# A graph-attention layer on one core: loops written out, x turned before it is normalised, and the first piece of x issued on one queue

## Chip, cores and metric

One core of a Trainium2 chip. The metric is device time in microseconds (us) for one execution, the median of several runs. Engines are called as the profile calls them: PE (TensorE) with its weight loads PEld, DVE (VectorE), ACT (ScalarE), POOL (GpSimd), SP (SyncE). ACTq and SPq are the DMA queues that ACT and SP issue to.

## What is computed

The reference, with N = 8192 rows, 512 features, 64 attention features and 1024 hidden units, cut to what matters:

```python
h = layernorm(x, ln1_g, ln1_b)                  # x: 8192 x 512
Wh = h @ W                                      # 8192 x 64
f_src, f_dst = Wh @ a[:64], Wh @ a[64:]
e = leaky_relu(f_src[:, None] + f_dst[None, :], 0.2)
att = softmax(where(adj > 0, e, -9e15), axis=1) # adj: 8192 x 8192 int32
x = x + (att @ Wh) @ fc_w.T + fc_b
h2 = layernorm(x, ln2_g, ln2_b)
return x + gelu(h2 @ fc1_w.T + fc1_b) @ fc2_w.T + fc2_b
```

## The kernel before, in words

The program has one stream of instructions for each engine, written by hand; the engines meet only at semaphores. It runs in three stages.

**The x stage.** x is taken in 16 pieces of 1 MB (512 rows, as 128 partitions with 4 groups k = 0 to 3 of 512 features). Four buffers `xin[0..3]` hold them; two of these are the slots of `adj_ring`, one is `xrows`, one is `work`, and the profile names them so. SP issues quarters 0 and 1 of a piece and ACT quarters 2 and 3 (`load_xin`, lines 265 and 448). For each piece DVE takes the row statistics (`stats`, lines 861 to 872), POOL turns the variance into 1/sqrt (`inverse_of`, lines 410 to 420), and then x is normalised in place: DVE does groups 0 and 1 (`normalise`, line 898), ACT groups 2 and 3 (line 479). PE turns each normalised group with four transposes into `turn` (line 673), ACT copies it to `xT` (`move_xT`, line 472), and PE multiplies it with the 66 columns of `wx` (`project_x`, line 659): W and the two products W·a, scaled by ln1_g. The row `crow`, made with ln1_b by the matmuls of line 651, is added by DVE in `keep_wh` (lines 901 to 909), which fills `whs`, `s_tab` and `d_tab`. On PE the transposes of group k are followed by the projection of group k-1. When group 3 of a piece is turned (`x_turned`), SP and ACT reload its buffer with the piece four further on. Pieces 0 to 3 are written out on every engine; the others run in `Fori` loops, whose wait values live in registers (`in_register`).

The constants W, a and the four layer-norm vectors (`lnc`) go through SP's queue, behind the first two quarters of piece 0 and ahead of those of pieces 1 to 3 (lines 272 to 278). DVE's preparation of `wx` waits for all of them (line 876).

**The tables.** When the last piece is projected, SP stores `s_tab` to DRAM and reads it back turned (lines 291 to 303), and DVE and ACT make the factors `uv`.

**The attention.** adj comes in 16 blocks n of 512 rows, each in 16 pieces of 1 MB. ACT turns int32 into bytes (line 524), DVE transposes (line 987), ACT and DVE make signs (lines 535 and 997), DVE makes masks (lines 1011 and 1013), and PE sums with them (`attend`, lines 712 and 714). The feed-forward part of earlier blocks (`fc1` lines 756 to 758, `fc2` lines 767 to 769) is placed between the attention's matmuls, slot j by slot j (`slot`, line 786). Blocks 0 and 1 are written out; PE's loop (line 822) covers n = 2 to 15, the loops of the other engines (lines 382, 626, 1205) n = 2 to 14, and POOL's loop (line 441) all 16. At slot 0 of a block PE starts with `fc1` (line 756); the instruction ahead of it is the last `fc2` matmul of slot 15 (line 769).

Of the kernel before, what the change touches and what calls it, by code (L numbers as in the profile page):

```python
# [24 lines left out]
F32 = mybir.dt.float32  # L25
# [39 lines left out]
def in_register(eng, value):  # L65

    return value if isinstance(value, int) else eng.snap(value)


def gat_layer(nc, x, adj, W, a, fc_wT, fc_b, ln1_g, ln1_b, ln2_g, ln2_b, fc1_wT, fc1_b, fc2_wT, fc2_b, out):  # L70
# [21 lines left out]
    def act_chunks(n, b):  # L92


        return range(3 if isinstance(n, int) and n == 0 else 1 if b in (3, 4, 5) else 2, 4)
# [6 lines left out]
    with ExitStack() as ctx:  # L102
# [33 lines left out]
        s_tab = sb("s_tab", [P, NT], F32)  # L136
        d_tab = sb("d_tab", [P, NT], F32)
# [9 lines left out]
        shift = sb("shift", [P, 2, 4], F32)  # L147
# [4 lines left out]
        minus = sb("minus", [P, 4], F32)  # L152
# [8 lines left out]

        whs = edges[:, :, :].bitcast(F32).rearrange("p a b -> p (a b)").rearrange("p (t f) -> p t f", f=F)
# [37 lines left out]
        aggr_begun = sem("aggr_begun")  # L200
# [4 lines left out]
        xhat_done = sem("xhat_done")  # L205
        xhat_act = sem("xhat_act")
# [21 lines left out]
        signs_begun = sem("signs_begun")  # L228
        dve_signs = sem("dve_signs")
        mask_step = sem("mask_step")  # L230
        masks_taken = sem("masks_taken")
# [32 lines left out]
        def _(sp):  # L264
            def load_xin(b, u, quarters=(0, 1)):

                for q in quarters:
# [69 lines left out]
            def ahead(n, j, last=False):  # L337

                if not (last and j >= 8):
                    due = in_register(sp, 16 * n + (j + 9 - RING))  # L340
                    sp.wait_ge(bytes_ready, due)
                    load_piece(n + (j + 8) // 16, (j + 8) % 16)
                if j == 4 and not last:
                    made = in_register(sp, 32 * n + 2)
# [15 lines left out]
            def iteration(n, first=False, last=False):  # L360

                for j in range(16):
                    ahead(n, j, last)
                    if j == 2 and not first:
                        due = in_register(sp, 2 * n - 3)
                        sp.wait_ge(out_added, due)
                        store(n - 2, 0)
                    if j == 6:
                        due = in_register(sp, 4 * n - 2)
                        sp.wait_ge(x1_done, due)  # L370
                        load_x(n - 1, 1)
                    if j == 10 and not first:
                        due = in_register(sp, 2 * n - 2)
                        sp.wait_ge(out_added, due)
                        store(n - 2, 1)
                    if j == 13:
                        due = in_register(sp, 4 * n)
# [4 lines left out]
            with sp.Fori(2, NB - 1) as n:  # L382
# [18 lines left out]
        def _(pool):  # L401
            pool.memset(mhalf[:], -0.5)
            pool.memset(eps[:], EPS)
            pool.memset(minus[:], -1.0)
# [19 lines left out]
            with pool.Fori(1, NBL // 2) as i:  # L424
# [16 lines left out]
            with pool.Fori(0, NB) as m:  # L441
# [5 lines left out]
        def _(act):  # L447
            def load_xin(b, u):

                for q in (2, 3):  # L450
# [12 lines left out]
            for u in range(4):  # L463
# [26 lines left out]
            with act.Fori(1, 3) as i:  # L490
# [9 lines left out]
            act.activation(u_tab[:, :, 0], d_tab[:], ACT.Exp, bias=dmax[:, 2:3])  # L500
            act.activation(u_tab[:, :, 1], d_tab[:], ACT.Exp, scale=SLOPE, bias=dmax[:, 3:4]).then_inc(exps_done, 1)
# [9 lines left out]
            def load_next(n, i, last=False):  # L511

                if not (last and i + RING >= 16):
                    done = in_register(act, 16 * n + (i + 1))
# [3 lines left out]
            def to_bytes(n, i):  # L518
# [3 lines left out]
                if not (isinstance(n, int) and n * 16 + i < BYTES):  # L522
# [4 lines left out]
            def take_signs(n, b):  # L527
# [3 lines left out]
                if not (isinstance(n, int) and 16 * n + b < CR):  # L531
                    act.wait_ge(masks_used, 16 * n + (b + 1 - CR))
                    act.sem_inc(signs_begun, 1)
# [92 lines left out]
            with act.Fori(2, NB - 1) as n:  # L626
# [21 lines left out]
        def _(pe):  # L648
            pe.wait_ge(prep_step, 6)
            for c in range(KC):  # L650
                mm = pe.matmul(rowp[:, 0, 0:66], b1rep[:, c, :], wx[:, c, :], start=(c == 0), stop=(c == KC - 1))
            mm.then_inc(prep_sums, 1)
            pe.wait_ge(prep_step, 11)
# [10 lines left out]
            def piece(b, u, before):  # L664

                for k in range(4):
                    if k < 2:
                        pe.wait_ge(xhat_done, 2 * b + (k + 1))
                    else:
                        pe.wait_ge(xhat_act, 2 * b + (k - 1))  # L670
                    for c in range(KC):
                        at = 512 * k + P * c
                        mm = pe.transpose(turn[:, k % 2, P * c:P * c + P], xin[u][:, at:at + P], ident[:])  # L673
                    mm.then_inc(x_turned, 1)
# [8 lines left out]
            piece(0, 0, False)  # L683
            for u in range(1, 4):
                piece(u, u, True)
            with pe.Fori(1, 4) as i:
                for u in range(4):
                    piece(4 * i + u, u, True)
# [11 lines left out]
            def attend(n, b):  # L700

                pe.wait_ge(mask_step, 32 * n + (2 * b + 2))
                pe.sem_inc(masks_taken, 1)
                if isinstance(n, int) and n == 0:
                    pe.wait_ge(uv_rest, 6 * (b // 4) + 6)
                for s in range(SUB):
                    if b == 0 and not (isinstance(n, int) and n == 0):
                        pe.wait_ge(evac_step, EV * n + (s + 1 - EV))
                        pe.sem_inc(masks_taken, 1)
# [8 lines left out]
            def turn_h(m, to=turn[:, 1, :]):  # L718
                pe.wait_ge(evac_step, EV * m + EV)
                if not (isinstance(m, int) and m == 0):  # L720
# [27 lines left out]
            def fc1(m, p, h, to=turn[:, 0, :], free=0):  # L748
# [3 lines left out]
                if not (isinstance(m, int) and m == 0 and p == 0 and h == 0):  # L752
# [8 lines left out]
            def fc2(m, p, h):  # L761
                pe.wait_ge(m_ready, 16 * m + (8 * p + h + 1))
                if h == 0 and not (isinstance(m, int) and m == 0 and p == 0):
# [58 lines left out]
            with pe.Fori(2, NB) as n:  # L822
# [36 lines left out]
        def _(dve):  # L859

            def stats(b, i, u):
# [6 lines left out]
                dve.sem_inc(aggr_begun, 1)  # L868
# [25 lines left out]
            def normalise(b, u):  # L894
                dve.wait_ge(rstd_ready, b + 1)
                for k in range(2):
                    xt = xin[u][:, D * k:D * k + D]
                    dve.tensor_scalar(xt, xt, mv[:, u % 2, k, 0:1], rstd[:, u % 2, k:k + 1], ALU.subtract, ALU.mult)\
                       .then_inc(xhat_done, 1)

            def keep_wh(b, u):

                dve.wait_ge(wh_done, b + 1)
# [376 lines left out]
```

## Time and profile before

| what | us |
|---|---|
| median of three runs | 1764.29 (1758.52, 1765.44, 1764.29) |
| the profiled execution | 1754.84 |
| its span, from first to last instruction | 1752.9 |
| PE busy in the span | 1627.2 |
| DVE busy | 1282.6 |
| ACT busy | 1200.5 |

All times inside the kernel are read from the one profiled execution, in us from the start of its span. In a timeline a row is a start, a duration, an engine and a line; the bracket at its end says how long the engine had stood still and what it waited for. Matmuls overlap each other in the pipeline, so their spacing is read from one start to the next.

### The profile page before, as it was taken

What the parts mean: (1) busy time and instruction counts of PE and PEld (TensorE: products, weight loads), DVE (VectorE), ACT (ScalarE), POOL (GpSimd) and SP (SyncE); (2) the same over time, 40 slices, a digit from 0 to 9 for tenths busy, and PEclk for the clock granted to TensorE, in tenths of its full rate; (3) what the DMA queues carried; (4) which work ended last, traced back from release to release, by engine and by line L of the source; (5) the groups of instructions that cost most, each with busy time, mean ns of one, the idle gap of its engine ahead of it and who ended that gap; (6) DMA issues with size and microseconds to landing.
All of it is one profiled execution on the core that took longest, in us unless ns stands there. A gap on an engine that the chain in (4) does not pass through costs nothing.

```text
span 1752.9 us, 40014 instructions
## 1 busy us (share of the span) xinstructions
PE 1627.2 (93%) x14105; PEld 1494.4 (85%) x14105; DVE 1282.6 (73%) x2429; ACT 1200.5 (68%) x1524; POOL 78.3 (4%) x202
## 2 busy tenths in 40 slices
PE   4882768999999999999999999999999999999998
PEld 4872657998999989899989899898999998989977
DVE  5757778877777777778777777777777877777553
ACT  3656668777777777777777677777777777777322
POOL 2210000000000000000000000000000000000000
PEclk9995889999999999999999999999999999999999
DMA  7738999897988888797979788787879787988110
GB/s 171 174 88 188 248 232 264 195 212 192 221 201 203 207 198 204 198 216 183 211 192 217 191 221 200 201 212 197 200 204 212 185 212 189 219 205 201 34 37 24
DMA packets 176793, 331.22 MB, mean 189 GB/s; under 512 B 22400, under 2 KB 22592, under 8 KB 174528
## 3 DMA queue, kind: packets, MB, share of 16 engines
q1 hardware_dynamic: 101312, 185.65, 42.4%
q10 hardware_dynamic: 75264, 142.64, 34.5%
q8 instruction: 140, 2.29, 0.6%
q14 instruction: 77, 0.63, 0.2%
HBM read 311.41 MB, written 16.81 MB: 187 GB/s over the span
## 4 chain that ended last, share of the span: by engine, by line
PE 84%; DMA 7%; ACT 3%; issue 3%; DVE 2%; ACTq 1%; SPq 0%; DVEq 0%
PE acc L712 18%; PE acc L714 18%; PE turn L756 7%; PE turn L758 7%; PE turn L757 7%; PE rowp L767 7%; PE rowp L768 7%; PE rowp L769 6%; DMA adj_ring<-in_adj 5%; PE rowp L659 2%; PE turn L745 1%; PE turn L673 1%; PE turn L735 1%; ACT byte_ring L524 1%; PE turn L736 1%
## 5 line engine op out<-in xcount | busy, mean ns | idle before, releaser
L712 PE MATMUL acc<-uv,edges 128*128 128x195 bf16 x4096 | 741.0, 250 | 56.5 <-DVE edges L1013 47.8
L714 PE MATMUL acc<-uv,signs 128*128 128x195 bf16 x4096 | 739.0, 251 | 0.0
L524 ACT ACTIVATE byte_ring<-adj_ring 128x2048 int8<-128x2048 int32 x256 | 486.2, 1900 | 77.2 <-DMA adj_ring<-in_adj 38.3
L712 PEld LDWEIGHTS acc<-uv,edges 128*128 128x128 fp8e4 x4096 | 407.4, 99 | 117.9 <-issue 116.8
L535 ACT ACTIVATE signs<-srows,d_tab 128x512 int8 (+1 forms) x541 | 428.3, 868 | 37.1 <-issue 32.6
L714 PEld LDWEIGHTS acc<-uv,signs 128*128 128x128 fp8e4 x4096 | 405.3, 99 | 1.0
L584 ACT ACTIVATE m_f<-turn,c 128x256 f32<-128x256 f32 x256 | 121.1, 473 | 346.3 <-PE turn L758 346.2
L756 PE MATMUL turn<-h2h,w1h 128*128 128x256 f32 x1024 | 303.6, 296 | 16.2 <-issue 13.4
L758 PE MATMUL turn<-h2h,w1l 128*128 128x256 f32 x1024 | 289.2, 282 | 0.0
L757 PE MATMUL turn<-h2l,w1h 128*128 128x256 f32 x1024 | 287.5, 281 | 0.0
L997 DVE TENSOR_SCALAR signs<-srows,nd_tab 128x512 uint8 (+1 forms) x483 | 221.8, 512 | 36.4 <-PE acc L714 36.3
L1116 DVE TENSOR_TENSOR m_l<-m_f,m_h 128x256 fp32r<-128x256 f32 x256 | 107.7, 421 | 173.4 <-ACT m_h L585 172.6
L756 PEld LDWEIGHTS turn<-h2h,w1h 128*128 128x128 f32 x1024 | 193.0, 188 | 25.7 <-issue 18.9
L767 PE MATMUL rowp<-w2h,m_h 128*128 128x512 f32 x512 | 200.5, 392 | 1.2 <-DVE m_l L1116 1.1
L768 PE MATMUL rowp<-w2l,m_h 128*128 128x512 f32 x512 | 201.0, 393 | 0.0
L769 PE MATMUL rowp<-w2h,m_l 128*128 128x512 f32 x512 | 200.7, 392 | 0.0
L757 PEld LDWEIGHTS turn<-h2l,w1h 128*128 128x128 f32 x1024 | 193.4, 189 | 3.4
L758 PEld LDWEIGHTS turn<-h2h,w1l 128*128 128x128 f32 x1024 | 192.8, 188 | 0.0
L1013 DVE SCALAR_TENSOR_TENSOR edges<-edges,signs 128x512 uint32<-128x512 uint32 x256 | 177.1, 692 | 8.8
L987 DVE STREAM_TRANSPOSE edges<-byte_ring 128x512 uint32<-128x512 uint32 x256 | 173.6, 696 | 12.3 <-ACT byte_ring L524 11.7
L1011 DVE SCALAR_TENSOR_TENSOR signs<-edges,signs 128x512 uint32<-128x512 uint32 x256 | 171.2, 669 | 2.4
L585 ACT ACTIVATE m_h<-turn,c 128x256 fp32r<-128x256 f32 x256 | 119.8, 468 | 0.0
(124 smaller groups left out, 1416.7 us busy)
## 6 DMA issues: line engine op xcount, KB each, us to landing
adj_ring<-in_adj ACTq DMA_DIRECT2D x512, 256.0 KB, 4.9
adj_ring<-in_adj SPq DMA_DIRECT2D x512, 256.0 KB, 4.1
xnext<-in_x SPq DMA_DIRECT2D x32, 512.0 KB, 5.2
out_rows<-xrows SPq DMA_DIRECT2D x32, 512.0 KB, 6.1
adj_ring<-in_x ACTq DMA_DIRECT2D x16, 256.0 KB, 5.4
adj_ring<-in_x SPq DMA_DIRECT2D x16, 256.0 KB, 5.2
srows<-f_src_rows SPq DMA_DIRECT2D x16, 256.0 KB, 5.8
xrows<-in_fc_wT SPq DMA_DIRECT2D x16, 256.0 KB, 8.7
```

The lines of the kernel that those rows point to most:

```text
L524: act.activation(byte_ring[:, at, :].bitcast(I8), adj_ring[:, slot, :], ACT.Sign, scale=-1.0, bias=0.5)\
L535: last = act.activation(sbi[:, b % CR, :, k], srows[:, n % 2, :], ACT.Sign, bias=d_tab[:, 4 * b + k:4 * b + k + 1])
L712: pe.matmul(acc[:, s, 0:PART], eb[:, (b // 4) % 2, b % 4, P * s:P * s + P, k], uv[:, c, 0:PART], start=(c == 0), stop=(c == NT - 1), skip_ ...
L714: mm = pe.matmul(acc[:, s, PART:2 * PART], sbm[:, b % CR, P * s:P * s + P, k], uv[:, c, PART:2 * PART], start=False, stop=(c == NT - 1), s ...
L756: pe.matmul(to[:, 0:256], w, h2h[:, p, c, :], start=(c == 0), stop=False)
L757: pe.matmul(to[:, 0:256], w, h2l[:, p, c, :], start=False, stop=False)
L758: mm = pe.matmul(to[:, 0:256], wl, h2h[:, p, c, :], start=False, stop=(c == KC - 1))
L767: pe.matmul(rowp[:, t, :], hi, w2h[:, h, :], start=(h == 0), stop=False)
L768: pe.matmul(rowp[:, t, :], hi, w2l[:, h, :], start=False, stop=False)
L769: mm = pe.matmul(rowp[:, t, :], lo, w2h[:, h, :], start=False, stop=(h == HC - 1))
L997: last = dve.tensor_scalar(sbu[:, b % CR, :, k], srows[:, n % 2, :], nd_tab[:, 4 * b + k:4 * b + k + 1], float(EDGE_BYTE), ALU.is_lt, ALU. ...
L1013: dve.scalar_tensor_tensor(e, e, EDGE_WORD, sg, ALU.bitwise_and, ALU.bitwise_xor).then_inc(mask_step, 1)
```

## The change

Every `Fori` loop on every engine becomes a Python loop, so each iteration has its own instructions and its wait values are constants; the register helper and the extra semaphore increments beside some waits (`masks_taken`, `aggr_begun`, `signs_begun`) go. In the x stage PE transposes x itself as soon as a piece has landed. The mean is taken out by subtracting from each column of `wx` its own mean over the 512 features, made by a second set of matmuls against ones and one DVE instruction; the factor 1/sqrt(var) is applied to the projected 264 columns in `keep_wh`. The two normalising instructions of DVE and of ACT for each piece are gone, and two of POOL's four. `keep_wh(b)` now stands behind `stats(b + 2)` in the same step instead of one step later, and works in three instructions: scale, add to `whs`, add to both tables at once. PE turns groups 0 and 1 of piece 0 ahead of the matmuls for the sums of the weights. ACT's queue issues all four quarters of piece 0; SP's queue begins with the constants.

```diff
         @block.sync
-            def load_xin(b, u, quarters=(0, 1)):
+            def load_xin(b, u):
...
-            load_xin(0, 0)
             sp.dma_start(wraw, W.rearrange("(c p) f -> p c f", p=P)).then_inc(const_landed, 16)
...
-            with sp.Fori(1, 4) as i:
+            for i in range(1, 4):
                 for u in range(4):
-                    used = in_register(sp, 16 * i + (4 * u - 12))
+                    used = 16 * i + (4 * u - 12)
...
         @block.gpsimd
                 pool.wait_ge(stats_done, b + 1)
                 if used:
-                    pool.wait_ge(xhat_act, 2 * b - 2)
-                pool.tensor_tensor(rstd[:, s, :], mv[:, s, :, 1], eps[:], ALU.add)
-                pool.tensor_tensor(shift[:, s, :], mv[:, s, :, 0], minus[:], ALU.mult).then_inc(var_step, 1)
-                pool.wait_ge(var_step, 2 * b + 1)
-                pool.tensor_tensor(rstd[:, s, :], rstd[:, s, :], mhalf[:], ALU.pow).then_inc(var_step, 1)
-                pool.wait_ge(var_step, 2 * b + 2)
-                pool.tensor_tensor(shift[:, s, :], shift[:, s, :], rstd[:, s, :], ALU.mult).then_inc(rstd_ready, 1)
+                    pool.wait_ge(wh_ready, b - 1)
+                pool.tensor_tensor(rstd[:, s, :], mv[:, s, :, 1], eps[:], ALU.add).then_inc(var_step, 1)
+                pool.wait_ge(var_step, b + 1)
+                pool.tensor_tensor(rstd[:, s, :], rstd[:, s, :], mhalf[:], ALU.pow).then_inc(rstd_ready, 1)
...
         @block.scalar
-            for u in range(4):
+            load_xin(0, 0, quarters=(0, 2, 1, 3))
+            for u in range(1, 4):
                 load_xin(u, u)
...
             def piece(b, u, first=False, more=True):
-                act.wait_ge(rstd_ready, b + 1)
-                for k in (2, 3):
-                    xt = xin[u][:, D * k:D * k + D]
-                    act.activation(xt, xt, ACT.Identity, scale=rstd[:, u % 2, k:k + 1], bias=shift[:, u % 2, k:k + 1])\
-                       .then_inc(xhat_act, 1)
-                if first:
-                    act.wait_ge(prep_sums, 1)
                 for k in range(4):
+                    if first and k == 3:
+                        act.wait_ge(prep_sums, 1)
                     move_xT(b, k)
                 if more:
                     load_xin(b + 4, u)
...
-                    act.sem_inc(signs_begun, 1)
...
         @block.tensor
+            def weight_sums():
+                pe.wait_ge(prep_step, 6)
+                for c in range(KC):
+                    mm = pe.matmul(rowp[:, 0, 0:66], b1rep[:, c, :], wx[:, c, :], start=(c == 0), stop=(c == KC - 1))
+                mm.then_inc(prep_sums, 1)
+                pe.wait_ge(prep_step, 11)
+                for c in range(KC):
+                    mm = pe.matmul(rowp[:, 1, 0:66], ones[:], wx[:, c, :], start=(c == 0), stop=(c == KC - 1))
+                mm.then_inc(prep_sums, 1)
+                pe.wait_ge(prep_step, 12)
...
+            def piece(b, u, landed):
+                pe.wait_ge(xin_landed[u], landed)
                 for k in range(4):
-                    if k < 2:
-                        pe.wait_ge(xhat_done, 2 * b + (k + 1))
-                    else:
-                        pe.wait_ge(xhat_act, 2 * b + (k - 1))
...
+                    if k == 3:
+                        pe.wait_ge(stats_step, b + 1)
+                    turn_x(b, u, k)
                     if k:
                         project_x(b, u, k - 1)
-                    elif before:
+                    else:
                         project_x(b - 1, u - 1, 3)
-                if before:
-                    pe.wait_ge(wh_ready, b)
+                    if k == 0:
+                        pe.wait_ge(wh_ready, b - 1)
...
+            pe.wait_ge(const_made, 2)
+            pe.wait_ge(xin_landed[0], 64)
+            turn_x(0, 0, 0)
+            turn_x(0, 0, 1)
+            weight_sums()
+            project_x(0, 0, 0)
...
-                pe.sem_inc(masks_taken, 1)
...
-            with pe.Fori(2, NB) as n:
+            for n in range(2, NB):
                 for j in range(16):
                     slot(n, j)
...
         @block.vector
-                dve.sem_inc(aggr_begun, 1)
+                if not (b < 2):
+                    dve.wait_ge(rstd_ready, b - 1)
...
+            dve.wait_ge(prep_sums, 2)
+            prep.wait()
+            prep.did(dve.scalar_tensor_tensor(wx, rowp[:, 1, 0:66].unsqueeze(1).to_broadcast([P, KC, F + 2]), -1.0 / D, wx,
+                                              ALU.mult, ALU.add))
...
-            def normalise(b, u):
...
+            def keep_wh(b, u):
+                dve.wait_ge(rstd_ready, b + 1)
                 dve.wait_ge(wh_done, b + 1)
                 got = rowp[:, u % 2, 0:264].rearrange("p (k f) -> p k f", k=4)
-                dve.tensor_tensor(whs[:, bass.ds(4 * b, 4), :], got[:, :, 0:F],
+                dve.tensor_tensor(wh_scaled[:, u % 2], got, rstd[:, u % 2, :].unsqueeze(2).to_broadcast([P, 4, F + 2]), ALU.mult)\
+                   .then_inc(wh_step, 1)
+                dve.wait_ge(wh_step, b + 1)
+                dve.tensor_tensor(whs[:, bass.ds(4 * b, 4), :], wh_scaled[:, u % 2, :, 0:F],
                                   crow[:, 0:F].unsqueeze(1).to_broadcast([P, 4, F]), ALU.add)
...
+                dve.tensor_tensor(sd_tab[:, :, bass.ds(4 * b, 4)].rearrange("p v t -> p t v"), wh_scaled[:, u % 2, :, F:F + 2],
+                                  crow[:, F:F + 2].unsqueeze(1).to_broadcast([P, 4, 2]), ALU.add).then_inc(wh_ready, 1)
...
+            stats(1, 0, 1)
+            split_fc()
             for u in range(4):
-                normalise(u, u)
...
                 stats(u + 2, (u + 2) // 4, (u + 2) % 4)
-                if u:
-                    keep_wh(u - 1, u - 1)
+                keep_wh(u, u)
```

The remaining `Fori` loops (ACT, DVE, SP, POOL and the second ones of each) are written out in the same way, and `split_fc` stays behind `stats(1)`.

## Rows read from the trace of the kernel before

**Rows 1.** The page: busy time, share of the span and instructions of each engine.

```profile
PE 1627.2 (93%) x14105; PEld 1494.4 (85%) x14105; DVE 1282.6 (73%) x2429; ACT 1200.5 (68%) x1524; POOL 78.3 (4%) x202
```

**Rows 2.** The page: chain of work that ended last, share by engine.

```profile
PE 84%; DMA 7%; ACT 3%; issue 3%; DVE 2%; ACTq 1%; SPq 0%; DVEq 0%
```

**Rows 3.** Windows: length; busy PE, PEld, DVE, ACT, POOL; granted clock, DMA share, GB/s.

```profile
20.00:24.00 4.00, 2.36 (x10) 2.20 (x11) 1.93 (x9) 0.00 (x0) 0.00 (x0) 1.00 1.02 246
...
80.00:92.00 12.00, 10.54 (x96) 10.07 (x95) 8.19 (x26) 7.37 (x12) 3.49 (x8) 1.00 0.73 175
...
411.00:506.00 95.00, 93.93 (x830) 86.42 (x829) 72.29 (x134) 69.94 (x89) 2.96 (x8) 1.00 0.84 203
```

**Rows 4.** Waits in 296 to 1660: in total us, times, longest us.

```profile
PE turn L756 <- issue: 13.4, 13, 1.2
```

**Rows 5.** Timeline, entry to PE's loop, from block 1 to 2.

```profile
336.61 0.39 PE L769 MATMUL rowp<-w2h,m_l 128*128 128x512 f32 x1
336.83 0.28 PE L756 MATMUL turn<-h2h,w1h 128*128 128x256 f32 x1
```

**Rows 6.** Timeline, inside PE's loop, from block 2 to 3.

```profile
430.42 0.39 PE L769 MATMUL rowp<-w2h,m_l 128*128 128x512 f32 x1
...
431.87 0.38 PE L756 MATMUL turn<-h2h,w1h 128*128 128x256 f32 x1 [1.07 <-issue]
```

**Rows 7.** Timeline of the x stage, 80 to 93.5.

```profile
83.17 0.60 PE L673 MATMUL turn<-ident,adj_ring 128*128 128x128 f32 x4
...
84.45 0.61 PE L673 MATMUL turn<-ident,adj_ring 128*128 128x128 f32 x4
...
85.25 0.83 SPq L268 DMA_DIRECT2D adj_ring<-in_x  x2
...
85.61 2.47 DVE L865 BATCH_NORM_STATS2 stat<-adj_ring 128x6 f32<-128x512 f32 x4 [1.58 <-DMA adj_ring<-in_x]
...
88.23 0.38 DVE L870 BATCH_NORM_AGGREGATE mv<-stat 128x2 f32<-128x6 f32 x4 [0.15 <-DVE stat L865]
...
91.97 1.88 DVE L865 BATCH_NORM_STATS2 stat<-adj_ring 128x6 f32<-128x512 f32 x3 [1.61 <-DMA adj_ring<-in_x]
```

**Rows 8.** Timeline of the start, 0 to 34.

```profile
17.16 0.29 DVE L879 COPY m_f<-srows 128x256 f32<-128x256 f32 x1 [6.48 <-DMA lnc<-in_ln_b]
...
20.12 1.97 PE L651 MATMUL rowp<-m_f,signs 128*128 128x66 f32 x8 [20.12 <-DVE signs L887]
...
22.27 0.73 DVE L893 TENSOR_SCALAR m_f<-m_f,lnc 128x66 f32<-128x66 f32 x4
...
25.45 1.97 PE L659 MATMUL rowp<-m_f,signs 128*128 128x66 f32 x8
...
30.53 1.00 PE L659 MATMUL rowp<-m_f,signs 128*128 128x66 f32 x8
...
31.59 0.66 PE L673 MATMUL turn<-ident,adj_ring 128*128 128x128 f32 x4
```

**Rows 9.** Timeline, end of the x stage, 112 to 135.

```profile
115.59 0.60 PE L673 MATMUL turn<-ident,work 128*128 128x128 f32 x4
...
120.15 1.96 PE L659 MATMUL rowp<-m_f,signs 128*128 128x66 f32 x16
...
122.15 0.42 DVE L905 TENSOR_TENSOR edges<-rowp,srows 128x256 f32<-128x256 f32 x1 [4.39 <-PE rowp L659]
...
122.86 1.94 SPq L293 DMA_DIRECT2D f_src_rows<-s_tab  x4
```

**Rows 10.** Groups by line: busy us, mean ns, idle before.

```profile
L905 DVE TENSOR_TENSOR edges<-rowp,srows 128x256 f32<-128x256 f32 (+1 forms) x16 | 6.8, 425 | 12.8 <-PE rowp L659 11.4 <-DVE mv L870 1.3
```

**Rows 11.** DMA issues in 0 to 30: KB each, median us to landing.

```profile
work<-in_x ACTq DMA_DIRECT2D x2, 256.0 KB, 10.9
...
lnc<-in_ln_b SPq DMA_DIRECT2D x2, 2.0 KB, 12.7
```

**Rows 12.** The page: DMA queue of instructions, packets, MB, share of 16 engines.

```profile
q8 instruction: 140, 2.29, 0.6%
```

More of the change, by code:

```diff
@@ L92, in act_chunks @@
     def act_chunks(n, b):
-        return range(3 if isinstance(n, int) and n == 0 else 1 if b in (3, 4, 5) else 2, 4)
+        return range(3 if n == 0 else 1 if b in (3, 4, 5) else 2, 4)
     EV = 14
@@ L264, in _ @@
         def _(sp):
-            def load_xin(b, u, quarters=(0, 1)):
-                for q in quarters:
+            def load_xin(b, u):
+                for q in (0, 1):
                     sp.dma_start(xin[u][Q * q:Q * q + Q, :],
@@ L381, in _ @@
             iteration(1, first=True)
-            with sp.Fori(2, NB - 1) as n:
+            for n in range(2, NB - 1):
                 iteration(n)
@@ L439, in layer_norm @@
                         .then_inc(rstd2_ready, 1)
-            with pool.Fori(0, NB) as m:
+            for m in range(NB):
                 layer_norm(m, 0)
@@ L447, in _, with load_xin @@
         def _(act):
-            def load_xin(b, u):
-                for q in (2, 3):
+            def load_xin(b, u, quarters=(2, 3)):
+                for q in quarters:
                     act.dma_start(xin[u][Q * q:Q * q + Q, :],
@@ L489, in _ @@
                 piece(u, u, first=(u == 0))
-            with act.Fori(1, 3) as i:
+            for i in range(1, 3):
                 for u in range(4):
@@ L513, in load_next @@
                 if not (last and i + RING >= 16):
[L514 removed]
+                    done = 16 * n + (i + 1)
                     act.wait_ge(bytes_ready, done)
@@ L521, in to_bytes @@
                 act.wait_ge(piece_landed[slot], 64 * (8 * n + (i // RING + 1)))
-                if not (isinstance(n, int) and n * 16 + i < BYTES):
+                if not (n * 16 + i < BYTES):
                     act.wait_ge(turned, 16 * n + (i + 1 - BYTES))
@@ L530, in take_signs @@
                     act.wait_ge(srow_landed, 16 * n + 16)
-                if not (isinstance(n, int) and 16 * n + b < CR):
+                if not (16 * n + b < CR):
                     act.wait_ge(masks_used, 16 * n + (b + 1 - CR))
-                    act.sem_inc(signs_begun, 1)
                 for k in act_chunks(n, b):
@@ L625, in _ @@
                 slot(1, j, halves=1)
-            with act.Fori(2, NB - 1) as n:
+            for n in range(2, NB - 1):
                 for j in range(16):
@@ L648, in _, with turn_x @@
         def _(pe):
[L649 to L653, printed above, removed]
+            def turn_x(b, u, k):
+                for c in range(KC):
+                    at = 512 * k + P * c
+                    mm = pe.transpose(turn[:, k % 2, P * c:P * c + P], xin[u][:, at:at + P], ident[:])
+                mm.then_inc(x_turned, 1)
+            def weight_sums():
[4 more added lines that the diff above has]
+                pe.wait_ge(prep_step, 11)
+                for c in range(KC):
+                    mm = pe.matmul(rowp[:, 1, 0:66], ones[:], wx[:, c, :], start=(c == 0), stop=(c == KC - 1))
+                mm.then_inc(prep_sums, 1)
+                pe.wait_ge(prep_step, 12)
             def project_x(b, u, k):
@@ L719, in turn_h @@
                 pe.wait_ge(evac_step, EV * m + EV)
-                if not (isinstance(m, int) and m == 0):
+                if not (m == 0):
                     pe.wait_ge(h2l_ready, 4 * m)
@@ L751, in fc1 @@
                     pe.wait_ge(h2l_ready, 4 * m + (2 * p + 2))
-                if not (isinstance(m, int) and m == 0 and p == 0 and h == 0):
+                if not (m == 0 and p == 0 and h == 0):
                     pe.wait_ge(gelu_done, 16 * m + (8 * p + h - free))
@@ L762, in fc2 @@
                 pe.wait_ge(m_ready, 16 * m + (8 * p + h + 1))
-                if h == 0 and not (isinstance(m, int) and m == 0 and p == 0):
+                if h == 0 and not (m == 0 and p == 0):
                     pe.wait_ge(out_added, 2 * m + p)
@@ L981, in turn_piece @@
                 dve.wait_ge(bytes_ready, 16 * n + (i + 1))
-                if i % SUB == 0 and not (isinstance(n, int) and 16 * n + 4 * st < 8):
+                if i % SUB == 0 and not (16 * n + 4 * st < 8):
                     dve.wait_ge(masks_used, 16 * n + (4 * st - 4))
@@ L990, in own_signs @@
             def own_signs(n, b):
-                if not (isinstance(n, int) and 16 * n + b < CR):
+                if not (16 * n + b < CR):
                     dve.wait_ge(masks_used, 16 * n + (b + 1 - CR))
@@ L1089, in add_attention @@
                     dve.wait_ge(x_biased, 2 * m + (p + 1))
-                    if not (isinstance(m, int) and m == 0):
+                    if not (m == 0):
                         dve.wait_ge(stored[p], 16 * m)
-                        dve.sem_inc(aggr_begun, 1)
                 dve.wait_ge(fc_done, at)
@@ L1204, in _ @@
                 slot(1, j, halves=1)
-            with dve.Fori(2, NB - 1) as n:
+            for n in range(2, NB - 1):
                 for j in range(16):
```

81 lines of the change are left out of this document (28 added, 53 removed).

## The prediction

> **What bounds the kernel now.** I began with busy times: PE works in 93% of the span, DVE and ACT in about 70% [rows 1]. The chain that ended last gives the same engine, 84% PE with 7% DMA and 3% "issue" [rows 2]. An average over stages can mislead, so the windows come next [rows 3]. Around 411 to 506, one block of the attention, PE is busy 93.9 of 95 us while DVE has 23 us to spare and ACT 25. Around 80 to 92, in the x stage, PE is busy 10.5 of 12 and the DMA share is only 0.73 at 175 GB/s, where the start of the kernel moves 246 GB/s with all engines full: neither is at its limit, so a chain of waits sets the pace there. The change touches both places, and I work them out apart.
>
> **Part 1: the written-out loops, in the attention.** Over the whole steady stretch PE's own waits are one row: 13 waits of 13.4 us in total ahead of line 756, for nothing but "issue" [rows 4]. These are the 13 turns from one iteration of PE's loop to the next (it runs 14 times). The trace holds the comparison that I want. At the entry to the loop, from written-out block 1 to block 2, the same two matmuls follow each other in 336.83 - 336.61 = 0.22 us [rows 5]. Inside the loop they stand 431.87 - 430.42 = 1.45 us apart [rows 6], a loss of 1.23 where the row calls 1.07 idle; the rest is the pipeline draining. So a turn costs the idle time plus 0.16, on average 13.4/13 + 0.16 = 1.19 us, and 13 of them 15.5. I add 0.5 for the slower restart of the pipeline behind each gap together and take **16 us**; the ends are 13.4 (idle alone) and 18. This is on the path, since PE waits for nothing else there. What is late next? At the entry to block 2, with no gap, the trace shows no later wait of PE, though DVE and ACT had just come through the same slot. The loops of DVE, ACT, SP and POOL have turns too, but work behind PE; I cost their removal, and that of the semaphore increments and register values, at nothing. If PE's cover were gone they would be worth a few us each way, because DVE and ACT have more than 20 us of slack in each block.
>
> **Part 2: the x stage.** Today the pace comes from a loop of waits. A buffer is reloaded when its last group is turned (85.25), DVE can take its statistics only when it lands (91.97, after standing still for 1.61), and behind these 3.0 us of statistics, in DVE's order, stands the normalising of an earlier piece, for which PE and ACT then wait [rows 7]. Between the first transposes of piece 1 (31.59, [rows 8]) and of piece 15 (115.59, [rows 9]) lie 84.0 us, 6.00 a piece.
>
> After the change nothing stands between landing and PE. What each engine then needs for a piece:
> - PE: unhindered, one group (four transposes and eight projection passes) follows the next in 84.45 - 83.17 = 1.28 us [rows 7], so 5.13 a piece.
> - DVE: statistics from 85.61 to 88.61, 3.0, with some 0.15 behind them; then `keep_wh`: a scaling of 264 columns and an addition of 256, each priced as line 905 at 0.425 [rows 10], and a small addition and a wait, together 0.3. That is 4.3, against 5.13.
> - ACT: four copies remain, and it loses two normalising instructions; it has its two DMA issues as before. It ends well inside 5.13.
> - DMA: 1.05 MB in 5.13 us asks for 204 GB/s, under the 246 of the start. A reload takes 6.7 us from issue to the start of the statistics and is now wanted by PE only three pieces later, 15 us. DVE comes to it in its order some 8.2 us after the buffer was free (the last projection of its own piece ends about 2.0 later, one group and a half; that of the next piece 5.13 after it; then 1.15 of `keep_wh`), so it has landed. The statistics must be done before the piece's last transposes (they share the buffer's release); they are, by a piece and a half.
> - POOL has two instructions less, and two pieces of time.
>
> So PE sets the pace, and 14 pieces save 14 x (6.00 - 5.13) = 12.2 us, the last piece another 0.2. The new waits of PE (for the landing, for the statistics at group 3, for `keep_wh` two pieces back) are met early by this table; if they were not, everything behind them on PE would wait as it does today.
>
> **Part 3: the start.** The constants release DVE at 17.16; the sums of the weights run on PE from 20.12 to 22.1, and `wx` is scaled by 23.0 [rows 8]. New behind that: eight matmuls of the same form, 2.0 us, and one DVE instruction of 264 columns, 0.45, with some latency: the first projection can start at 25.6. It started at 25.45 before, because the normalising and two groups of transposes lay there; these now run at about 8, when piece 0 has landed. So the start costs +0.15. PE's projections here take 1.97 us for eight where they take 1.00 from 30.5 on; the granted clock reads 1.00, the 2.4 GHz level, in the row for 20 to 24 [rows 3], where the eight passes of line 651 are as slow, so the row does not explain it and I keep the old times. If PE came to speed sooner, 1.5 us would be gained.
>
> Do the constants land earlier, without two quarters of x ahead of them on SP's queue? The small vectors, 2 KB each, took 12.7 us to land, longer than the last 256 KB of x on ACT's queue with 10.9 [rows 11]: issued at about the same time, they land behind the other queue's x. That queue now carries two quarters more and SP's two fewer, so the bytes ahead are the same and I take no gain. The bounds are a loss of 1 us and a gain of 4, which is the time in which the two quarters would move.
>
> The Trainium skill, "DMA: Bandwidth & Descriptors", section on queues, rings and completion order, says that each DMA engine takes turns between the queues packet by packet. By this rule the constants, first in their queue, would not wait for the other queue to empty and would come some 4 us sooner, and the sum would be 4 us lower. The landing of the vectors behind the x of the other queue speaks against it.
>
> **Part 4: the end of the x stage.** Before, from the first instruction of the last `keep_wh` (122.15) to SP's store 0.71 us passed [rows 9]; with scaling, wait, addition and table 1.15: +0.45. The tables and the first two blocks, where adj's transfers set the pace, then move as a whole.
>
> **Sum.** -16 - 12.4 + 0.15 + 0.45 = -28 us. The profiled execution (1754.84, span 1752.9) would become 1727. It was 9.5 below the median of the runs, 1764.29; I put the same saving on the median and predict **1736**. A measurement of this kernel can tell about 0.5%, 9 us, from no change.
>
> **The rivals.**
> - *The written-out code is fetched too late* (the slower side). A program without loops must bring each instruction once, and PE could stop wherever the next part of the code has not come. Its place is PE's stream in the attention, its price by the turns of today 1.19 us for each stop. The instruction queue moved 140 packets in the old run [rows 12], about ten for each iteration; if each cost a stop, the kernel would be slower by 140 x 1.19 - 28 = 139 us, 1903. The point from which it decides is 28/1.19 = 24 stops for no gain, 31 for a clear loss. For it: the turns show that a stop on fetched code exists. Against it: most of these packets already come in the middle of an iteration, where PE waits for nothing, and block 1, written out, has no "issue" row of PE in it. Chance 0.05.
> - *The x stage keeps its pace.* If the transfers land later when they come closer together, or DVE's order makes the new waits late, 6.0 a piece stays: -16 + 0.6, 1749. For it: in rows 3 the share is 0.73 at only 175 GB/s, so 204 means 0.85. Against it: the start runs at 246, and PE wants a reload only after 15 us. Chance 0.10.
> - *The turns of PE's loop are hidden anyway*: something else, DVE's or ACT's work at slot 0, is late by 1 us when PE comes sooner. Then -12, 1752. The seamless entry at 336.83 speaks against it. Chance 0.06.
> - *The constants come earlier*, as the rule has it: 1732. Chance 0.08.
> - *Neither part works*, or the two together are lost in something unseen: within 0.5% of 1764. Chance 0.05.
>
> The forecast itself, 1728 to 1742 on the median's scale, has 0.66.
>
> **How the numbers follow.** The forecast, the earlier constants and the two half gains (1749 and 1752, both more than 9 us below 1764) make faster: 0.66 + 0.08 + 0.10 + 0.06 = 0.90; I move 0.03 of the half gains to "same", since they lie near its edge: 0.87, 0.08, 0.05. The range reaches down to 1720, for runs that come out on the profiled execution's scale (1727) with a part of the earlier constants, and up to 1753 to take in both half gains.
>
> **What would show it.** Right: no wait of PE ahead of line 756's successor at a block's start, successive blocks 93.7 to 94 us apart instead of 95.0; transposes of successive x pieces 5.1 us apart and SP's store of `s_tab` at about 111 instead of 122.9; first projection at 25 to 26. Wrong: "issue" gaps on PE elsewhere in a block; PE in the x stage waiting for x's landing or DVE standing still for it; the first projection several us off 25.6.

## The result, and the profile after

The median fell from 1763.64 to 1732.59 us (four runs of each): ratio 0.9825, 95% interval 0.9801 to 0.9849. The forecast was 1736. The profiled execution of the changed kernel took 1732.60 with a span of 1730.8, so the two profiled executions differ by 22.2 and the medians by 31; the sections below come back to that.

The page after, as in [rows 1, 2, 12]:

```profile
PE 1630.9 (94%) x14113; PEld 1504.7 (87%) x14113; DVE 1264.9 (73%) x2398; ACT 1179.2 (68%) x1492; POOL 70.1 (4%) x169
...
q8 instruction: 111, 1.82, 0.5%
...
PE 87%; DMA 7%; ACT 3%; DVE 2%; issue 0%; ACTq 0%; SPq 0%; DVEq 0%
```

"Issue" is gone from the chain, and the queue of instructions moves 111 packets where it moved 140. PE's loop alone decides this: the queue moves 109 packets when only PE's loop is written out (experiment 1) and 140 when only the others' are (experiment 2). That fits code fetched again at each turn of PE's loop.

**The attention.** A window of one block (length; busy PE, PEld, DVE, ACT, POOL; granted clock, DMA share, GB/s), to be set beside [rows 3], and the timeline where block 2 ends and block 3 begins, beside [rows 6]:

```profile
382.00:476.00 94.00, 94.00 (x832) 86.80 (x831) 71.90 (x133) 70.05 (x88) 2.95 (x8) 1.00 0.86 205
```

```profile
424.45 0.39 PE L765 MATMUL rowp<-w2h,m_l 128*128 128x512 f32 x1
424.68 0.28 PE L752 MATMUL turn<-h2h,w1h 128*128 128x256 f32 x1
```

PE is busy for the whole window, and the two matmuls stand 0.23 us apart where they stood 1.45 apart. PE has no wait left in the steady stretch. The 13 spacings of blocks that PE's loop turned through are 93.81 us where they were 95.07 on average, 16.3 us together. From the first `fc1` matmul (294.24 before, 288.29 after) to the end of the span it took 1458.7 and takes 1442.5: 16.2 us less.

**The x stage.** The timeline of PE's and DVE's first steps, beside [rows 8]:

```profile
17.70 0.29 DVE L876 COPY m_f<-srows 128x256 f32<-128x256 f32 x1 [4.71 <-DMA lnc<-in_ln_b]
...
23.61 1.97 PE L644 MATMUL rowp<-m_f,ones 128*128 128x66 f32 x8 [0.97 <-DVE m_f L890]
...
26.11 1.97 PE L652 MATMUL rowp<-m_f,signs 128*128 128x66 f32 x8 [0.53 <-DVE m_f L893]
...
32.80 1.06 PE L633 MATMUL turn<-ident,adj_ring 128*128 128x128 f32 x4
...
38.57 1.81 PE L652 MATMUL rowp<-m_f,signs 128*128 128x66 f32 x8
...
41.03 1.07 PE L652 MATMUL rowp<-m_f,signs 128*128 128x66 f32 x8
```

The eight projection passes take 1.81 to 1.97 us until 41, where the kernel before came to 1.00 at 30.5. Until then a group of transposes and projections needs 2.46 us and not 1.28. After it the pace is what was forecast, with a few exceptions like this one:

```profile
83.64 2.10 ACTq L436 DMA_DIRECT2D adj_ring<-in_x  x2
...
84.27 0.60 PE L633 MATMUL turn<-ident,xrows 128*128 128x128 f32 x4
...
85.55 0.61 PE L633 MATMUL turn<-ident,xrows 128*128 128x128 f32 x4
85.78 1.09 ACT L458 ACTIVATE signs<-turn 128x512 f32<-128x512 f32 x2 [1.56 <-PE turn L633]
...
86.44 1.11 PE L652 MATMUL rowp<-m_f,signs 128*128 128x66 f32 x8 [0.28 <-ACT signs L458]
...
117.84 0.33 SPq L282 DMA_DIRECT2D f_src_rows<-sd_tab  x1
```

Two groups are 85.55 - 84.27 = 1.28 apart. Then ACT, held by its two DMA issues for 2.1 us, copies late, and PE waits. The store of `s_tab` comes at 117.84 [rows 9: 122.86], 5.0 us earlier, and not at 111.

Two parts of the change meet in this stage, its loops written out and x turned before it is normalised, and no run separates them. In the kernel before, the first transposes of pieces 2, 3 and 4 are 5.77 us apart and those behind them, which PE takes in its loop, 5.8 to 6.4. PE has no issue row there, but ACT's issue rows ahead of line 479 grow from 0.25 us to as much as 0.9, and PE's waits for ACT's copies from 0.4 to as much as 1.0. How much of the gain is the loops' is therefore not shown.

So the 22.1 us between the two spans are 5.0 in the x stage, 0.9 between the store and the first `fc1` (171.4 became 170.4), and 16.2 in the attention. Two questions were open: whether the loops of the other engines really cost nothing, and why PE came to its full pace 11 us later.

### The profile page after: what moved, and what is told of

The parts are those of the page before. It is cut to its first block, busy times and chain, and to the rows that moved or that the text cites. A ratio compares the mean times of both kernels' runs of the same rounds, so it can differ in the third digit from the quotient of the medians.

```text
span 1730.8 us, 34418 instructions
## 1 busy us (share of the span) xinstructions
PE 1630.9 (94%) x14113; PEld 1504.7 (87%) x14113; DVE 1264.9 (73%) x2398; ACT 1179.2 (68%) x1492; POOL 70.1 (4%) x169
## 4 chain that ended last, share of the span: by engine, by line
PE 87%; DMA 7%; ACT 3%; DVE 2%; issue 0%; ACTq 0%; SPq 0%; DVEq 0%
PE acc L708 19%; PE acc L710 19%; PE turn L752 7%; PE turn L754 7%; PE turn L753 7%; PE rowp L763 7%; PE rowp L764 7%; PE rowp L765 7%; DMA adj_ring<-in_adj 5%; PE rowp L652 3%; ACT byte_ring L505 2%; PE turn L633 2%; PE turn L741 1%; PE turn L731 1%; DMA lnc<-in_ln_b 1%; PE turn L732 1%
## 5 line engine op out<-in xcount | busy, mean ns | idle before, releaser
L515 ACT ACTIVATE signs<-srows,sd_tab 128x512 int8<-128x512 f32 x541 | 428.3, 867 | 21.0 <-PE acc L710 20.8
L989 DVE TENSOR_SCALAR signs<-srows,nd_tab 128x512 uint8<-128x512 f32 x483 | 222.2, 512 | 22.5 <-PE acc L710 22.4
L1101 DVE TENSOR_TENSOR h2l<-turn,h2h 128x512 fp32r<-128x512 f32 x60 | 41.5, 691 | 109.2 <-ACT h2h L558 109.2
```

The costliest lines, as they stand in the source:

```text
L515: last = act.activation(sbi[:, b % CR, :, k], srows[:, n % 2, :], ACT.Sign, bias=d_tab[:, 4 * b + k:4 * b + k + 1])
L989: last = dve.tensor_scalar(sbu[:, b % CR, :, k], srows[:, n % 2, :], nd_tab[:, 4 * b + k:4 * b + k + 1], float(EDGE_BYTE), ALU.is_lt, ALU. ...
```

## The experiments

**1. PE's loop alone.** To the kernel before:

```diff
-            with pe.Fori(2, NB) as n:
+            for n in range(2, NB):
```

> The kernel before with PE's attention loop (line 822) alone written out. My theory: 13 turns of 1.19 to 1.25 us go, 15.5 to 16.5 us, about -0.9%; blocks 93.8 us apart and no issue row of PE ahead of line 756; the turns of ACT's and DVE's loops, which stay, show in their own issue rows and cost PE nothing. Rival: those turns, up to 3 us on ACT, come late once PE does not stand still itself; PE then waits for masks or for gelu in slots 0 to 2 of each block and less than 8 us is gained.

Ratio to before 0.9962 (0.9947 to 0.9978), median 1753.69 in ten runs against 1760.76. The waits of PE, and those of ACT on issue, in 296 to 1640 (total us, times, longest):

```profile
PE turn L756 <- ACT m_h L585: 5.2, 7, 1.6
PE turn L756 <- DVE h2l L1111: 2.3, 1, 2.3
...
ACT signs L535 <- issue: 35.4, 12, 3.8
...
ACT byte_ring L524 <- issue: 15.6, 14, 2.2
```

The rival was right. PE's issue row is gone, but ACT still stands still for up to 3.8 us at a turn of its own loop, gelu comes late in 7 of the 13 turns, and PE waits for it. (The second row is the wait ahead of the very first `fc1`, behind the tables.) Blocks are 93.8 to 95.6 apart, 94.42 on average: of the 16.3 us of the 13 spacings 8.4 are gained. From first `fc1` to end it takes 1451.7, 7.0 less than before, since the first block is also 1.5 longer than before; experiment 4 shows why. About half of the gain is missing.

**2. The others' loops without PE's.** The same line for SP, ACT, DVE and POOL, with PE's loop kept.

> The kernel before with the attention loops of SP, ACT, DVE and POOL written out and PE's loop kept. Theory W (a block's turn costs the longest of the engines' turns that the others wait for, and PE's own 1.2 us lies beside part of the others'): PE keeps its 13 issue gaps, blocks stay 95.0 to 95.1 apart, no change, within 2 us. Rival: the other engines' turns cost time of their own beside PE's, and 5 us or more are gained.

Ratio 0.9999 (0.9978 to 1.0019), and PE keeps its gaps:

```profile
PE turn L756 <- issue: 12.4, 13, 1.2
PE turn L756 <- DVE h2l L1111: 2.8, 1, 2.8
```

Theory W holds: the 13 spacings are 95.00 on average where they were 95.07, so under PE's own turn the others' turns cost nothing that these runs can tell. (The second row is again the wait ahead of the first `fc1`.)

**3. PE's and ACT's loops.**

```diff
-            with pe.Fori(2, NB) as n:
+            for n in range(2, NB):
...
-            with act.Fori(2, NB - 1) as n:
+            for n in range(2, NB - 1):
```

> The kernel before with the attention loops of PE and ACT written out; those of DVE, SP and POOL stay. Theory A (in the run with PE's loop alone written out it is ACT's turn, 3 us of issue, that makes PE wait for gelu): blocks are 93.8 to 93.9 apart, some 9 us less in the span than with PE's loop alone, apart from what the first pieces do. Rival D: DVE's turn is as late, and blocks stay at 94.2 or more.

Every block but the first (92.46) and the last (73.48) is 93.81 apart, and a window shows PE without a pause, though DVE, SP and POOL keep their loops:

```profile
388.00:482.00 94.00, 94.00 (x831) 86.80 (x831) 72.38 (x135) 70.38 (x89) 2.97 (x8) 1.00 0.88 205
```

From first `fc1` to end it takes 1442.2, 16.5 less than before, the whole gain of the changed kernel. This is one run, of 1739.50. Theory A holds, and rival D falls. So of the five loops of the attention two mattered: PE's, and, behind it, ACT's.

**4. The two kernels again.** Both unchanged, for the moment of full pace.

> The kernel before, unchanged, profiled a second time. Theory H (what PE did earlier decides when it comes to full rate): the eight projection passes of line 659 fall from 1.97 to 1.00 us at the same place as in the first profile, at 30 to 31 us, and the store of s_tab is at 122 to 124. Rival S (the moment scatters from execution to execution): the place is elsewhere, up to 41 as in the changed kernel, and the span is longer than 1752.9 by up to 7 us.

> The changed kernel, unchanged, profiled a second time. Theory H (the order of PE's work at the start decides when it comes to full rate): the eight projection passes fall to 1.00 us at about 41 again and the store of s_tab is at 117 to 118. Rival S (it scatters while PE runs this mix of transposes and projections): full rate comes elsewhere between 31 and 41, and the store moves with it by up to 5 us.

> The changed kernel once more, beside the two variants of its start on the same chip, to compare medians. Theory S (the moment of full rate scatters, 30 to 45 us in the runs so far, and moves the x stage by up to 5 us): median 1731 to 1733, ratio 0.982 to 0.984, and the profiled execution again differs from the first two in that moment.

The kernel before repeats: 30.8, store at 122.84. The changed kernel does not: 36.9 and 31.5 where its first profile had 41.2, with the store at 115.99 and 112.92. Theory H falls here. The runs of experiments 1 to 3 say the same from the other side. Their x stage is that of the kernel before, and full pace comes at 32.8, 45.5 and 35.1. The last two were measured on the same chip, so a difference between chips does not explain it. These are the projections of experiment 2:

```profile
42.90 1.81 PE L659 MATMUL rowp<-m_f,signs 128*128 128x66 f32 x8
...
45.36 1.09 PE L659 MATMUL rowp<-m_f,signs 128*128 128x66 f32 x8
```

All profiled executions, in us. "Full pace at" is where the passes of a group go over from the long spacing to the short one for good; the trace's records of a granted clock of 1.00 begin at the same moment:

| kernel | full pace at | store of s_tab | first fc1 | span |
|---|---|---|---|---|
| before | 30.5 | 122.86 | 294.24 | 1752.9 |
| before, again | 30.8 | 122.84 | 294.31 | 1756.3 |
| PE's loop out (1) | 32.8 | 123.95 | 295.59 | 1747.3 |
| PE's and ACT's out (3) | 35.1 | 124.12 | 295.30 | 1737.5 |
| the others' out (2) | 45.5 | 128.73 | 301.65 | 1761.1 |
| after | 41.2 | 117.84 | 288.29 | 1730.8 |
| after, again | 36.9 | 115.99 | 286.56 | 1730.4 |
| after, third | 31.5 | 112.92 | 286.36 | 1728.9 |
| queue part undone (5) | 33.1 | 113.18 | 286.32 | 1728.8 |
| no early turn (6) | 33.1 | 114.44 | 286.95 | 1729.5 |
| no early turn, again (6) | 40.5 | 118.22 | 289.30 | 1731.8 |
| 70 fills (7) | 35.2 | 115.25 | 286.12 | 1729.2 |
| 143 fills (7) | 32.9 | 113.16 | 286.84 | 1729.5 |
| 143 fills, again (7) | 32.9 | 112.46 | 285.91 | 1729.8 |

Read at like moments, the new x stage is worth what the first pair hid: 9.9 us between full pace at 30.5 and 31.5 (122.86 and 112.92), 8.1 between 35.1 and 36.9 (124.12 and 115.99). The columns show two more things. A store at 113 does not bring the first `fc1` forward as far as it should: 173.4 lie between them in the third profile of after, 170.4 in the first and 171.4 before. So of the 9.9 us of the first of these two comparisons 7.9 are left at the first `fc1`; in the second nothing is lost. The stage behind, where adj's transfers are about half of the chain, takes up to 2 us. Why it does was not tried.

The second profile of the kernel before has the x stage of the first and is 3.4 us longer all the same. Of this, 2.8 lie in the first block of the attention (95.21 from first `fc1` to first `fc1`, and 92.46 in the first profile), 0.6 in the turns of PE's loop. Windows of the first 8 us of that block, first profile and second:

```profile
294.00:302.00 8.00, 7.76 (x69) 7.28 (x70) 6.64 (x13) 7.23 (x10) 0.00 (x0) 1.00 1.02 255
294.00:302.00 8.00, 7.69 (x49) 7.32 (x50) 6.26 (x12) 5.55 (x8) 0.00 (x0) 0.60 1.04 244
```

The granted clock is 0.60 on average where it was 1.00, and PE gets through 49 matmuls instead of 69. The first block of experiments 1 and 2 (93.97 and 93.92) has the same, at 0.79, so this too scatters from execution to execution.

**5. The queue part undone.**

```diff
-            load_xin(0, 0, quarters=(0, 2, 1, 3))
-            for u in range(1, 4):
+            for u in range(4):
                 load_xin(u, u)
```

and `load_xin(0, 0)` stands at the head of SP's queue again.

> The changed kernel with quarters 0 and 1 of piece 0 back at the head of SP's queue, as before. My theory (the constants land when the other queue's x is through, so nothing is gained by going first): DVE is released at 17.0 to 17.7, as in both kernels, piece 0 lands at 7.7 instead of 10.1, and neither changes the first projection by more than 0.7 us. Rival (the queues take turns packet by packet, and the change of queues did bring the constants forward against something else that held them back): the constants land 2 us or more later, at 19 to 21, and the first projection with them.

```profile
7.44 2.47 DVE L861 BATCH_NORM_STATS2 stat<-adj_ring 128x6 f32<-128x512 f32 x4 [7.44 <-DMA adj_ring<-in_x]
...
16.83 0.29 DVE L876 COPY m_f<-srows 128x256 f32<-128x256 f32 x1 [6.50 <-DMA lnc<-in_ln_b]
...
25.24 1.97 PE L652 MATMUL rowp<-m_f,signs 128*128 128x66 f32 x8 [0.53 <-DVE m_f L893]
```

The constants release DVE at 16.83 with x ahead of them on their queue and at 17.70 without; the first projection is at 25.24 and 26.11. Going first gains nothing; it loses 0.9 us at this point, a little more than the 0.7 that my theory allowed, and the rival, which had the constants 2 us or more later in this run, falls. The other profiles agree: the first sums of the weights, which wait for the constants, start at 19.6 to 20.2 in the six with x ahead of them on SP's queue and at 20.5 to 21.1 in the eight without. Why going first makes them later was not tried. The single run took 1730.62, and nothing of it can be told at the end.

**6. No early turn.**

```diff
-            turn_x(0, 0, 0)
-            turn_x(0, 0, 1)
             weight_sums()
+            turn_x(0, 0, 0)
+            turn_x(0, 0, 1)
```

> The changed kernel with PE's first two groups of transposes put behind the sums of the weights again. Theory H: PE, which then works from 20.7 on without the early stretch at 10 to 12 and the pause behind it, comes to full rate near 30 to 33 as in the kernel before; although the two groups now cost 1.9 us at about 26, the store of s_tab comes at 113 to 116 instead of 117.8. Rival S or a rival in which the stretch from 20.7 on alone counts: full rate near 41 as in the changed kernel, and the store 1 to 2 us later, at 119 to 120.

> The changed kernel with the first two groups of transposes behind the sums of the weights, measured longer. Theory S: turning early saves 1.9 us of PE's work at 26 us and changes nothing in the scatter, so this variant is 0 to 2 us slower in the median than the changed kernel. Rival H (the early stretch with its pause delays full rate): 2 to 5 us faster, with full rate at 31 to 35 again.

The first profile, full pace at 33.1, spoke for H. The second, at 40.5, took that back. The median of six runs is 1734.93 beside 1732.71 for the changed kernel measured with it; ratios 0.9843 (0.9820 to 0.9865) and 0.9823 (0.9799 to 0.9847) overlap. The 2.2 us lie at the edge of the 0 to 2 that theory S asked for, and are not clear of noise.

**7. PE kept busy.** Transposes of the identity into PSUM that is unused at that time; the output is the same. The kernel with 143 (58, 76, 6 and 3; that with 70 has 30 and 40):

```diff
+            def fill(times):
+                for i in range(times):
+                    pe.transpose(acc[:, i % 4, 0:P], ident[:], ident[:])
...
             pe.wait_ge(const_made, 2)
+            fill(58)
             pe.wait_ge(xin_landed[0], 64)
             turn_x(0, 0, 0)
             turn_x(0, 0, 1)
+            fill(76)
             weight_sums()
```

> The changed kernel with 70 transposes of the identity into a PSUM tile that is unused there, 30 ahead of the first transposes and 40 behind them, so that PE is busy from 2 to about 20 us where it stands still now. Theory H: PE is at full rate by 26, the first pieces take 5.13 each, DVE sets the pace for one or two of them, and the store of s_tab is at 110.5 to 113: the span is 5 to 7 us shorter, 1724 to 1726. Rival: keeping PE busy makes no difference, full rate comes at about 41, span 1730 to 1732, or 1 us more where the last of the 40 hold up the sums of the weights.

> The changed kernel with 143 transposes of the identity into unused PSUM at the start: 58 ahead of the first transposes, 76 behind them, and 6 and 3 in the two gaps around the second sums, so that PE never stands still for more than about 1 us from 2 us on. In the run with 70 it came to full rate at 4.5 and lost it again behind its pause from 17.2 to 20.6. Theory H: it keeps full rate into the first piece, both sums and the first pieces are quick, the first projection comes at 24 to 25, the store of s_tab at 110 to 112.5 and the span is 1723 to 1726. Rival: full rate is lost in the mix of projections all the same and the store is at 114 or later, as with 70.

> The kernel with 143 filling transposes, measured longer beside the changed kernel. If the quicker start (store of s_tab 3 to 5 us sooner) reaches the end: median 4 to 7 us below the changed kernel's in the same call, 1725 to 1728. Rival (the stage behind, where adj's transfers and the tables set the pace, takes part of it up, as in the one profile seen): 0 to 3 us below.

The timeline of PE with 70:

```profile
1.70 4.85 PE L674 MATMUL acc<-ident 128*128 128x128 f32 x30 [1.70 <-POOL ident L395]
10.04 1.09 PE L633 MATMUL turn<-ident,adj_ring 128*128 128x128 f32 x8 [3.49 <-DMA adj_ring<-in_x]
10.97 6.20 PE L674 MATMUL acc<-ident 128*128 128x128 f32 x40
20.55 1.11 PE L640 MATMUL rowp<-m_f,signs 128*128 128x66 f32 x8 [3.38 <-DVE signs L891]
22.63 1.97 PE L644 MATMUL rowp<-m_f,ones 128*128 128x66 f32 x8 [0.97 <-DVE m_f L897]
```

and with 143:

```profile
20.76 1.11 PE L645 MATMUL rowp<-m_f,signs 128*128 128x66 f32 x8 [1.24 <-DVE signs L893]
...
22.84 1.97 PE L650 MATMUL rowp<-m_f,ones 128*128 128x66 f32 x8 [0.31 <-DVE m_f L899]
...
32.88 1.04 PE L659 MATMUL rowp<-m_f,signs 128*128 128x66 f32 x8
```

Back-to-back transposes do bring PE to full pace within 4 us (at 4.5 with 70 and 5.6 with 143, from 1.7 on): the turned piece and the first sums take 1.09 and 1.11 where they took 1.94 and 1.98. But PE loses it again at 22 to 23, with 143 fills after standing still for no more than 1.24 us, and stays slow through the mix of projections until 33 to 35. Theory H fails in both, since full pace is not kept. The rivals are not met whole either: with 70 full pace comes at 35.2 and not at about 41, and with 143 it is lost as the rival said, but the store is at 113.16 and 112.46 and not at 114 or later. The medians are 1733.65 with 70, a ratio of 0.9859 (0.9829 to 0.9888) to before, and with 143 1725.28 and 1729.10 in two sets of runs, 0.9790 (0.9752 to 0.9829) and 0.9808 (0.9781 to 0.9834). In the second of these the kernel with 143 lies 3.6 us below the changed kernel (1732.71), between what theory and rival asked for; the intervals overlap, and its own runs spread over 8.7 us. It may be a little faster; that isn't shown.

## Why the prediction came out right, and where it was wrong

The time, the range and the sign were right: 1736 forecast, 1732.6 measured. That the medians came so close is in part luck, as the sum below shows. By its own steps:

- **Part 1, right in size, wrong in one clause.** 16 us were forecast. From first `fc1` to end 16.2 were measured in the first pair, and the 13 spacings of PE's loop give 16.3 against the first profile of before and 16.9 against the second. But "I cost their removal ... at nothing" was half the truth. The other engines' turns cost nothing only as long as PE's stands over them (experiment 2). With PE's alone gone ACT's takes back about half (experiment 1: 7.9 of 16.3 over the 13 spacings). The entry to block 2, which I took as proof that nothing is late next, could not show it: there ACT enters its loop for the first time and does not turn. The rival of a hidden turn was the right mechanism; the change escaped it since it writes out ACT's loop too.
- **Part 2, right in mechanism, 1.6 us too large.** Pieces are 5.13 apart as worked out from the spacing of groups, PE sets the pace, and DVE never waits for a landing. The mean from piece 1 to 15 is 5.24 in the third profile of after (32.15 to 105.57 for the first transposes): three pieces are 0.3 to 0.7 us longer, where ACT's issue of a reload holds back its copies, as in the rows of 83.64 to 86.44. So 14 pieces save 10.6 us, 12.2 forecast. "It ends well inside" overlooked that a DMA issue, 2.1 us there, can hold ACT's stream.
- **Part 3, the step that failed.** "I keep the old times" took the 30.5 of one execution as a property of the kernel. It scatters between 30.5 and 45.5 over the profiles, in both x stages. In the first pair this alone moved the store by some 5 us. The reading of the granted clock that stands behind it was wrong too: the 1.00 in the row for 20 to 24 has no record of the clock behind it, and the slow passes are most likely those of the 1.2 GHz level (last section). The first projection was 0.5 late (26.11, 25.6 forecast): the constants came 0.5 later, inside the bounds given. The constants' rival, with turns taken packet by packet, fell: the Trainium skill, "DMA: Bandwidth & Descriptors", section on queues, rings and completion order, has them turn by turn, and by that alone first in the queue would have been sooner. Experiment 5 has it 0.9 later, so here something else decides; what, no run shows.
- **Part 4.** From the last `keep_wh` (116.84) to the store 1.00 passed, 1.15 forecast.
- **Sum.** -28 was forecast for the profiled execution and -22 measured; on the medians -31. The first profile of the kernel before was among its quickest runs (1754.84; the last eleven lie between 1754.9 and 1769.1): it had the earliest full pace of all and a granted clock of 1.00 in the whole first block. Where full pace comes alike (30.5 and 30.8 before, 31.5 in the third profile of after) the spans differ by 24.0 and 27.4. So the terms of the sum explain 24 to 27 of the 31. The rest would come out if full pace came later, or the clock fell more often, in the runs of before that were not profiled; no trace shows whether it did.

The rival of code fetched too late can be dropped for this kernel: PE has no issue row in the attention, with each iteration written out. That agrees with the Trainium skill, "Runtime: NRT & Kernel Launch", section on instruction fetch mechanics, which says that fetching runs ahead in sequence and that a taken branch breaks it; the trace puts the price of a turn here at up to 1.2 us for PE.

## What to carry to other kernels

When every engine runs its own loop, the turn of the loop stops each of them, and the shadows overlap: look for the second longest before costing the rest at nothing, and write out the loops together. A pace taken from one profiled execution should be read in a second one before it is a term of a sum, above all PE's in the first tens of microseconds. A stage that ends earlier is worth what the stage behind lets through: here up to 2 of 10 us were given back.

## What the hardware showed that was not expected

The granted clock is printed as 1.00, the 2.4 GHz level, in windows where PE's passes take twice their later time (26 to 41 us after the change, 24 to 30 before). PE works in these windows nearly without a pause (14.9 of 15.0 us busy):

```profile
26.00:41.00 15.00, 14.89 (x72) 14.89 (x73) 10.39 (x30) 2.99 (x5) 3.11 (x4) 1.00 0.36 84
```

The kernel with 143 fills tells what this is. Its passes have the same long durations from 22.8 to 32.9, and there the granted clock is printed:

```profile
22.70:32.90 10.20, 10.06 (x48) 9.78 (x49) 7.15 (x20) 1.19 (x2) 1.21 (x2) 0.50 0.55 115
```

It is 0.50, the 1.2 GHz level. The slow passes at the start are therefore most likely those of the lower level in every kernel. In each of the 14 traces the records of the clock begin with its first rise (30.5 before, 41.2 after, 4.5 and 5.6 with the fills), and a window ahead of it prints 1.00 without a record behind it. So in a window of the first microseconds the mean duration of one form shows the level, and the printed clock does not. And the same engine that reached full pace in under 4 us of transposes alone needed 5 to 20 us of the projection mix.
